# Pairwise field products summed over half tiles: quads of half fields, with additions on VectorE and by DMA

### What does this kernel compute?

```python
e = jnp.stack([tbl_f[ids[:, f]] for f in range(32)], axis=1)   # 1024 x 32 x 64
rows, cols = np.triu_indices(32, k=1)
p, q = e[:, rows, :], e[:, cols, :]
pij = jnp.einsum('bpe,dpe,bpd->bp', p, kernel, q)              # 1024 x 496
z = pij @ W.T + b                                              # 1024 x 256
h = jnp.concatenate([z, dense_ctx], axis=1)                    # 1024 x 272
h = jnp.maximum(h @ W_top1 + b_top1, 0.0)                      # 1024 x 512
h = jnp.maximum(h @ W_top2 + b_top2, 0.0)                      # 1024 x 256
y = h @ W_top3
```

### What does the change do?

All pieces are 256 rows wide. Where a step before multiplied the products of two pairs of fields, a "quad" step takes the four fields of a quad: the weights are laid out so that one unit gives the first 32 numbers of each of the four fields, and the second unit the other 32. The second operand, four half fields on 128 partitions, is copied from `pairs_sb` by DMAs on ScalarE's queue. The two halves of a group (two steps) stand beside each other in one buffer and may be added before they are summed: every fourth quad group of pieces 1 and 2 on VectorE, every quad group from the 94th of 128 on by an accumulating DMA on GpSimd's queue, the others not at all. An added group has four sum matmuls, one that isn't has eight. The 16 inner products within quads ("full", "lone") stay as they were, in groups of their own. In the first piece each pair is taken singly, and the first kernel loads wait for gathers.

```diff
+QUAD_STEPS = [[("quad", _m, _q)] for _at, _m in enumerate(PAIR_ORDER) for _q in QUAD_ORDER[:_at // 2]]
+GROUP_STEPS = 2
...
+GROUP_ORDER = _quads[:6] + _inners[:2] + _quads[6:26] + _inners[2:] + _quads[26:]
+GROUPS = len(GROUP_ORDER)
...
+DMA_FOLDS_FROM = 94
+FOLDED_BY = {}
+for _piece in range(PIECES):
+    for _g, (_kind, _k) in enumerate(GROUP_ORDER):
+        if _kind == "quads":
+            if GROUPS * _piece + _g >= DMA_FOLDS_FROM:
+                FOLDED_BY[_piece, _g] = "dma"
+            elif _piece > 0 and _k % 4 == 0:
+                FOLDED_BY[_piece, _g] = "dve"
...
+LAGS = {None: 3, "dve": 4, "dma": 8}
+BATCHES = [(piece, (g, g + 1)) for piece in range(PIECES) for g in range(0, GROUPS, 2)]
...
+GROUP_BUFFERS = 6
+GROUP_COLS = GROUP_STEPS * BANK_COLS
...
@@ sync
+            load_kernels(0)
+            for load in range(1, KERNEL_SLOTS):
+                sp.wait_ge(pair_gathered[load - 1], 16 * 2 * TILES_A_PIECE)
                 load_kernels(load)
...
@@ gpsimd, after its gathers
+            for piece, g in FOLDS["dma"]:
+                first, second = both_parts(piece, g)
+                pool.wait_ge(product_ready, GROUP_END[piece, g] + 1)
+                nc.gpsimd.dma_start(out=first, in_=second, accum_op=ALU.add
+                                    ).then_inc(fold_landed[buffer_of(piece, g)], 16)
...
@@ scalar, copy_take
+                nc.scalar.activation(pairs_sb[:, home, pairs[0]:pairs[-1] + 1, :],
+                                     flat_bank_pair(FILL_OF_TAKE[k])[:, 0:count * WIDTH].rearrange(
+                                         "p (m w) -> p m w", w=WIDTH), ACT.Copy).then_inc(take_copied, 1)
+                if pairs[0] % 2 == 0 and pairs[-1] > 1:
+                    act.wait_ge(take_copied, k + 1)
+                    for q in reversed(range(max(pairs[0] // 2, 1), pairs[-1] // 2 + 1)):
+                        for field in range(4):
+                            for part in range(2):
+                                row = EMB * (field % 2) + SPLIT * part
+                                nc.scalar.dma_start(quads_sb[SPLIT * field:SPLIT * (field + 1), home, q, part, :],
+                                                    pairs_sb[row:row + SPLIT, home, 2 * q + field // 2, :]
+                                                    ).then_inc(quad_ready[q], 16)
...
@@ vector
+            def fold(piece, g):
+                first, second = both_parts(piece, g)
+                dve.wait_ge(product_ready, GROUP_END[piece, g] + 1)
+                nc.vector.tensor_tensor(first, first, second, ALU.add).then_inc(group_folded, 1)
...
+                if i == 0 and batch_that_frees(piece, g) is not None:
+                    dve.wait_ge(batch_reduced, batch_that_frees(piece, g) + 1)
                 dve.wait_ge(filled, FILL_OF_STEP[k] + 1)
+                if kind == "quad":
+                    dve.wait_ge(quad_ready[n], 16 * 8 * (piece + 1))
+                    second = quads_sb[:, home, n, :, :].unsqueeze(2)
+                    nc.vector.tensor_tensor(quad_products(piece, g)[:, :, i, :, :], inner[:, :, :, :],
+                                            second.to_broadcast([P, 2, 2, WIDTH]), ALU.mult
+                                            ).then_inc(product_ready, 1)
...
+                if i == 0 and g > 0 and FOLDED_BY.get((piece, g - 1)) == "dve":
+                    fold(piece, g - 1)
...
@@ tensor
+            def reduce_quads(piece, g):
+                _, k = GROUP_ORDER[g]
+                tile, position = k // POSITIONS, k % POSITIONS
+                columns = quad_selector[:, 28 - 4 * position:60 - 4 * position]
+                by = FOLDED_BY.get((piece, g))
+                if by == "dve":
+                    pe.wait_ge(group_folded, FOLDS["dve"].index((piece, g)) + 1)
+                elif by == "dma":
+                    buffer = buffer_of(piece, g)
+                    landed = [group for group in FOLDS["dma"] if buffer_of(*group) == buffer].index((piece, g)) + 1
+                    pe.wait_ge(fold_landed[buffer], 16 * landed)
...
+                parts = 1 if by else 2
+                for part in range(parts):
+                    for s in range(4):
+                        last = matmul(sums_bank(tile)[32 * s:32 * s + 32, :], columns, quad_tile(piece, g, part, s),
+                                      start=tile < ROW_TILES - 1 and position == 0 and part == 0,
+                                      stop=part == parts - 1 and (position == POSITIONS - 1 or k == QUAD_GROUPS - 1),
+                                      tile_position=(0, 32 * s))
```

More of the change, by code:

```diff
@@ L15 @@
 H1_TILES, H2_TILES = H1_DIM // P, H2_DIM // P
+QUADS = FIELDS // 4
+SPLIT = EMB // 2
 PAIR_ORDER = tuple(range(FPAIRS - 1, -1, -1))
[L21 to L33, removed]
@@ L48 @@
-LOADS_A_PIECE = len(UNITS) // UNITS_A_LOAD
-LOADS = len(PIECES) * LOADS_A_PIECE
-LOAD_COLS = UNITS_A_LOAD * P
+QUAD_ORDER = tuple(range(QUADS - 1, -1, -1))
+WIDTH = 256
+PIECES = BATCH // WIDTH
+TILES_A_PIECE = WIDTH // P
+QUAD_STEPS = [[("quad", _m, _q)] for _at, _m in enumerate(PAIR_ORDER) for _q in QUAD_ORDER[:_at // 2]]
+INNER_STEPS = []
+for _half in (QUAD_ORDER[0:4], QUAD_ORDER[4:8]):
+    _twos = (_half[1::-1], _half[3:1:-1])
+    INNER_STEPS += [[("full", 2 * q, 2 * q + 1) for q in two] for two in _twos]
+    INNER_STEPS += [[("lone", 2 * q, 2 * q + 1) for q in two] for two in _twos]
@@ new lines, with group_steps @@
+GROUP_STEPS = 2
+QUAD_GROUPS = len(QUAD_STEPS) // GROUP_STEPS
+_quads = [("quads", k) for k in range(QUAD_GROUPS)]
+_inners = [("inners", k) for k in range(len(INNER_STEPS) // GROUP_STEPS)]
+GROUP_ORDER = _quads[:6] + _inners[:2] + _quads[6:26] + _inners[2:] + _quads[26:]
+GROUPS = len(GROUP_ORDER)
+def group_steps(g):
+    kind, k = GROUP_ORDER[g]
+    return (QUAD_STEPS if kind == "quads" else INNER_STEPS)[GROUP_STEPS * k:GROUP_STEPS * (k + 1)]
+PIECE_STEPS = [(g, i, units) for g in range(GROUPS) for i, units in enumerate(group_steps(g))]
@@ new lines @@
+STEPS = [(piece, *step) for piece in range(PIECES) for step in PIECE_STEPS]
+GROUP_END = {(step[0], step[1]): k for k, step in enumerate(STEPS)}
+POSITIONS = 8
+ROW_TILES = 4
+ROWS = ROW_TILES * P
+INNER_ROW = 4 * (QUAD_GROUPS - (ROW_TILES - 1) * POSITIONS)
+INNER_TILES = [(k, i) for k, units in enumerate(INNER_STEPS) for i in range(4 if units[0][0] == "full" else 2)]
+INNER_SERIAL = {tile: d for d, tile in enumerate(INNER_TILES)}
+DENSE_ROW = INNER_ROW + 2 * (len(INNER_TILES) // 4)
+DENSE_ROWS = 32 - DENSE_ROW
@@ L51, with quad_row, inner_row @@
+def quad_row(k, block, n):
+    return k // POSITIONS * P + 32 * block + 4 * (k % POSITIONS) + n
+def inner_row(tile, parity):
+    d = INNER_SERIAL[tile]
+    return (ROW_TILES - 1) * P + 32 * (d % 4) + INNER_ROW + 2 * (d // 4) + parity
+STEP_COLS = 2 * P
+STEPS_A_LOAD = 2
+LOAD_COLS = STEPS_A_LOAD * STEP_COLS
+LOADS_A_PIECE = len(PIECE_STEPS) // STEPS_A_LOAD
+LOADS = PIECES * LOADS_A_PIECE
 KERNEL_SLOTS = 8
-GATHER_SLOTS = 8
+GATHER_CELLS = 16
 BANK_PAIRS = 3
 BANK_COLS = 2 * HALF
[L57 to L65, removed]
@@ L69 @@
[L69 to L81, removed]
@@ new lines @@
+FOLDED_BY = {}
[6 more added lines that the diff above has]
+                FOLDED_BY[_piece, _g] = "dve"
+FOLDS = {engine: [group for group, by in FOLDED_BY.items() if by == engine] for engine in ("dve", "dma")}
+LAGS = {None: 3, "dve": 4, "dma": 8}
+BATCHES = [(piece, (g, g + 1)) for piece in range(PIECES) for g in range(0, GROUPS, 2)]
@@ new lines, with buffer_of, batch_that_frees @@
+BATCH_END = [GROUP_END[piece, groups[-1]] for piece, groups in BATCHES]
+REDUCE_AFTER = {}
+_after = 0
+for _b, (_piece, _groups) in enumerate(BATCHES):
+    _after = max(_after, BATCH_END[_b] + max(LAGS[FOLDED_BY.get((_piece, g))] for g in _groups))
+    REDUCE_AFTER.setdefault(min(_after, len(STEPS) - 1), []).append(_b)
+GROUP_BUFFERS = 6
+GROUP_COLS = GROUP_STEPS * BANK_COLS
+def buffer_of(piece, g):
+    return (GROUPS * piece + g) % GROUP_BUFFERS
+def batch_that_frees(piece, g):
+    old = GROUPS * piece + g - GROUP_BUFFERS
+    return old // 2 if old >= 0 else None
@@ L102, in step_pairs, with last_group_of_tile @@
+def last_group_of_tile(piece, tile):
+    if tile == ROW_TILES - 1:
+        g = GROUPS - 1
+    else:
+        g = GROUP_ORDER.index(("quads", POSITIONS * (tile + 1) - 1))
+    return GROUPS // 2 * piece + g // 2
 def step_pairs(k):
-    return {pair for u, _ in STEPS[k][2] for pair in UNITS[u][1:]}
+    pairs = set()
+    for kind, a, b in STEPS[k][3]:
+        pairs |= {a, 2 * b, 2 * b + 1} if kind == "quad" else {a, b}
+    return pairs
 def first_step(piece, m):
@@ L110, in last_step_of_load @@
 def last_step_of_load(load):
[L111 to L118, removed]
-TAKES = []
[L120 to L125, removed]
+    return STEPS_A_LOAD * (load + 1) - 1
+GATHERS = [(piece, m) for piece in range(PIECES) for m in PAIR_ORDER]
+TAKES = []
+for _piece in range(PIECES):
+    _count = 1 if _piece == 0 else BANK_COLS // WIDTH
```

(156 more changed lines are left out.)

206 lines of the change are left out of this document (71 added, 135 removed).

### What does the profiler show before the change?

The page is one execution under the profiler, slowest core; times in us unless marked ns, Lnnn a source line. Parts: engine busy times, 40 slices in busy tenths (PEclk is TensorE's granted clock), DMA queues, the critical chain, the costliest instruction groups (busy, mean ns, idle before and its releaser), DMA issues.

```text
span 457.2 us, 7737 instructions
## 1 busy us (share of the span) xinstructions
PE 430.1 (94%) x3312; PEld 222.1 (49%) x3312; DVE 303.4 (66%) x286; ACT 34.3 (8%) x55; POOL 241.9 (53%) x260
## 2 busy tenths in 40 slices
PE   0887999799999999999999999999999999999997
PEld 0545566577667767676633333333333333334443
DVE  0037566588878787888778878878788788870000
ACT  1020010000010000000100000000100000001213
POOL 5777777777567777777777777777400000000000
PEclk9999899999999999999999999999999999999999
DMA  7524343344434444445432222322211100000000
GB/s 260 127 52 120 77 115 99 84 124 127 121 98 121 107 129 109 123 119 128 113 72 73 72 50 72 77 71 75 61 47 51 42 23 1 1 0 0 1 0 0
DMA packets 24053, 35.94 MB, mean 79 GB/s; under 512 B 6322, under 2 KB 7090, under 8 KB 24020
## 3 DMA queue, kind: packets, MB, share of 16 engines
q1 hardware_dynamic: 15828, 27.05, 19.8%
q0 software_dynamic: 8192, 8.40, 9.9%
HBM read 35.43 MB, written 0.00 MB: 78 GB/s over the span
## 4 chain that ended last, share of the span: by engine, by line
PE 76%; POOL 15%; issue 5%; DMA 2%; DVE 1%; ACT 0%; DVEq 0%
PE banks L627 42%; PE row_sums L553 22%; POOL gathered L348 15%; PE banks L576 6%; PE banks L587 3%; PE banks L532 3%; DMA gathered<-in_tbl,ids_sb 2%; DMA ids_sb<-in_ids 0%; DVE products L461 0%; PE banks L599 0%; DVE products L467 0%; DVE products L469 0%; ACT fields L394 0%; DVEq L188 0%; DVE fields L478 0%
## 5 line engine op out<-in xcount | busy, mean ns | idle before, releaser
L348 POOL DMA_INDIRECT gathered<-in_tbl,ids_sb x256 | 241.7, 944 | 84.1 <-issue 75.0
L627 PE MATMUL banks<-fields,kernels 64*128 64x256 f32 (+1 forms) x1536 | 244.5, 460 | 4.5 <-DVE products L461 2.4
L627 PEld LDWEIGHTS banks<-fields,kernels 64*128 64x128 f32 x1536 | 140.4, 187 | 105.7 <-DVE products L455 40.7
L455 DVE TENSOR_TENSOR products<-banks,fields 128x1024 f32<-128x1024 f32 (+1 forms) x128 | 144.4, 1183 | 35.9 <-PE banks L627 35.9
L461 DVE TENSOR_TENSOR products<-banks,fields 128x1024 f32<-128x1024 f32 x116 | 134.8, 1215 | 50.0 <-PE banks L627 49.9
L553 PE MATMUL row_sums<-products,selector 128*32 128x256 f32 (+1 forms) x1488 | 120.3, 456 | 0.0
L553 PEld LDWEIGHTS row_sums<-products,selector 128*32 128x32 f32 x1488 | 42.1, 110 | 64.9 <-issue 32.0
L532 PE MATMUL banks<-identity_sb,gathered 128*128 128x128 f32 x128 | 19.9, 286 | 19.5 <-DMA gathered<-in_tbl,ids_sb 19.5
L363 ACT ACTIVATE fields<-banks 128x1024 f32<-128x1024 f32 (+1 forms) x25 | 17.8, 717 | 245.3 <-PE banks L532 245.3
L532 PEld LDWEIGHTS banks<-identity_sb,gathered 128*128 128x128 f32 x128 | 13.7, 142 | 31.4 <-issue 16.4
L576 PE MATMUL banks<-sums,w_head 128*128 128x512 f32 x64 | 27.9, 594 | 0.0
(11 more groups left out here) (18 smaller groups left out, 21.9 us busy)
## 6 DMA issues: line engine op xcount, KB each, us to landing
kernels<-in_kernel_stream SPq DMA_DIRECT2D x96, 256.0 KB, 2.7
gathered<-in_tbl,ids_sb POOLq DMA_INDIRECT x256
fields<-in_w_top SPq DMA_DIRECT2D x1, 512.0 KB, 3.7
fields<-in_w_rows SPq DMA_DIRECT2D x1, 512.0 KB, 4.6
w_top_sb<-in_w_top SPq DMA_DIRECT2D x1, 512.0 KB
ids_sb<-in_ids SPq DMA_DIRECT2D x1, 128.0 KB, 2.1
identity_sb<-in_identity SPq DMA_DIRECT2D x1, 64.0 KB, 4.2
sums<-in_dense_t SPq DMA_DIRECT2D x4, 16.0 KB
```

Of the source, the lines that this page charges most:

```text
L348: nc.gpsimd.indirect_dma_start(gathered[:, slot, t, EMB * odd:EMB * (odd + 1)], None, tables[field], bass.IndirectOffsetOnAxis(ap=ids_sb[: ...
L455: nc.vector.tensor_tensor(made, inner[:, 0, :, :], second, ALU.mult).then_inc(product_ready, 1)
L627: last = matmul(bank_pair(FILL_OF_STEP[k])[:, chunk, width * i:width * (i + 1)], kernels[rows, load % KERNEL_SLOTS, at:at + P], fields[row ...
```

### What were the times without the change?

| what | value |
|---|---|
| median of 3 runs | 461.46 us (460.73 to 462.01) |
| profiled execution, its own time | 459.14 us |
| its span in the trace | 457.2 us |
| TensorE (PE) busy | 430.1 us, 94% |
| VectorE (DVE) busy | 303.4 us, 66% |
| GpSimd (POOL) busy | 241.9 us, 53% |
| ScalarE (ACT) busy | 34.3 us, 8% |
| granted TensorE clock, mean | 0.996 of full speed |
| chain that ended last | PE 76%, POOL 15%, issue 5% |

### Faster or slower?

Run time went up by 6.0%.

The changed kernel takes 488.73 us (median of 4 runs, 488.42 to 490.1) against 461.13 us for the kernel before: a ratio of 1.0604, 95% interval 1.0588 to 1.0619. It is 27.6 us slower, where 444 us had been forecast.

A forecast was written before the change was run, and what follows sets the result against it. TensorE was to set the pace once the gathers are ahead, VectorE in the last piece. Halved sums -20.5, narrower steps -4.9, VectorE +3, piece starts +5 = -17.4 us, giving 444 us; 8 in 10 between 432 and 475 us.

The forecast's parts named there:

- the starts of the three later pieces: At each later piece's start VectorE waits for a transpose, a copy and eight small DMA copies: 5 us added.
- 30 additions by DMA: Sums of 30 groups halved by accumulating DMAs, each saving four 256-column matmuls, 0.47 us, all on the path.
- the banks' slack: At later pieces' starts, slack in the banks was to bring three waits of 2 us each down to 5 us.
- the strongest way to slower: DMA queues: if accumulations read both halves, 4.4 us a group, 30 groups some 59 us late, about 503 us; slower 0.28.
- the rival: Full DMA queues from the 30 accumulating transfers make the kernel slower, at about 503 us; slower in all 0.28.
- the sum's own case: The 30 groups' additions by DMA fit the queues and save 0.47 us each; total 444 us, faster 0.64.
- the 3.0 us at which the prediction saw its whole gain eaten up: Time per DMA-added group at which delay cancels the gain; every 0.1 us a group costs 3 us.
- 3 us for VectorE: Last piece: VectorE's 1.22 us a step becomes the limit, and additions use up spare time; 3 us less gain.
- The 4.9 us for narrower pieces: 512-column steps of 0.935 + 0.48 us become 256-column steps at 1.38 us: 128 x 0.04 = 4.9 us gained.
- left the first piece unchanged: The first piece was to stay tied to the gathers, with no term of its own in the sum.

### Why was the prediction wrong?

Two terms of the sum failed. The prediction gave 5 us to the starts of the three later pieces, which cost 30.9 us, and counted 14.1 us as gained by 30 additions by DMA, which lost 6.4 us. Together that is 46.4 us; the rest of the change came out about 2 us better than its terms, and the forecast of 444 us was missed by 44.7 us. (The parts are counted with the additions taken away first.)

**The main cause: ScalarE's queue at the start of each piece.** The prediction put the wait for transpose, copy and half-field copies at 2 us for each of three pieces, "less with the banks' slack: 5 us". It looked at the landing of the copies and not at the engine that issues them, and the banks gave no slack but were what ran out. One issue holds ScalarE's queue for 0.62 us; the four pairs that are transposed together ask for 16, so 10.2 us pass before ScalarE can copy the next four. Until then these occupy a pair of PSUM banks that the second step of the piece needs. In the trace of the changed kernel TensorE waits 7.9, 8.2 and 11.2 us for this copy at the three starts. With the first transposes of a piece made some eight steps earlier, and no addition by DMA, the kernel took 451.4 us; with the late transposes, and no addition by DMA, 482.3 us. The starts thus cost 30.9 us, more than the whole 27.6 us that the change lost. By the trace with late transposes and no addition by DMA, 24.2 us of it are the three waits, and 6.8 us the work right after them, which ran at the lower level of TensorE's clock (0.50 granted after the first of them). The Trainium skill, in "Perfetto Trace Analysis", section "What 'DMA-bound' means", counts the issuing engine's sequencer among the things that a DMA-bound kernel can be bound on; the trace agrees with its 10.17 us of uninterrupted issues, though here a compute engine's copy is what was held up.

**The second cause: additions by DMA.** The sum had 30 x 0.47 us as gained, and the prediction named full queues as the strongest way to slower. That mechanism is what happened in the last piece, so the rival held there and the sum's own case didn't. It was priced at 3.5 us for an addition and 0.88 us for a kernel load, 4.4 us a group; measured, from the shares of the queues, they are 2.66 and 0.86 us (23.9% of 486.6 us for 35.44 MB, 0.262 MB a load), 3.5 us a group, against VectorE's 2.43 us and beyond the 3.0 us at which the prediction saw its whole gain eaten up. In the changed kernel the queues are full over the last piece (share 0.95), and taking the additions away makes it 6.4 us faster, 482.3 us. With the starts repaired they cost 24.9 us (476.3 against 451.4 us), since then they also wait behind the gathers in GpSimd's program, once for 17.9 us. Twenty additions that no gather delays still gain nothing (454.4 us); ten spread out gain 3.1 us (448.3 us).

That an addition fills the queues twice as long as a copy of the same bytes was measured: 2.66 against 1.30 us. The Trainium skill, "Collectives: The Full Stack", section "The bandwidth ceiling: the fold count and why AG ≠ RS ≠ AR", says of reductions between cores that the addition is not what costs, but its two reads; these runs agree in the factor, and do not show which part of the DMA engine sets it. With the starts repaired and the 30 additions replaced by plain copies of the same bytes the kernel took 459.1 us, with the additions 476.3 us.

**What was right.** The engines' own times: a product 1217 ns on VectorE as before, four 256-column inner steps 3.65 us, an addition on VectorE 1215 ns (an estimate of 1.2 us). The gain of the rest of the change is there as well: with both costs out of the way it takes 451.4 us, 9.6 us less than before, with the 14 additions on VectorE and 256-column pieces throughout. For these two terms the sum had 14 x 0.47 + 4.9 = 11.5 us, less 3 us for VectorE. How the 9.6 us divide among them was not tried. The 4.9 us for narrower pieces rested on means over 230 to 425 us (0.935 + 0.48 us a step). The chain of the kernel before doesn't show them in the steady steps: four 512-column steps and their sums take 3.63 + 1.85 = 5.48 us, four of 256 columns 3.65 + 1.86 = 5.51 us. If the narrower pieces gained, it was elsewhere, so it is in part luck that the total came out near.

```profile
402.72 3.63 PE banks L627 x16
406.36 1.85 PE row_sums L553 x16
```

**Where the two causes overlap.** Stalls at the starts made the steps late, and so let the gathers end before TensorE came to the sums that need the first addition: in the changed kernel this addition is issued at 331.3 us, right after the last gather, while TensorE stands still at the third start. That is why repairing either cost alone brings only 12.5 us (the starts) or 6.4 us (the additions), and both 37.4 us. What each cost is worth thus depends on what is repaired first; the starts are worth more both as the only repair (12.5 against 6.4 us) and as the last one (30.9 against 24.9 us).

**Open.** The prediction left the first piece unchanged; it ends 3.2 us later in the profile. TensorE waits there 10.3 us for ScalarE's copies, and 9.6 us also with the later starts repaired, and the chain runs through the issues of ScalarE at 65 to 71 us, but nothing was run to separate this.

### What carries over to other kernels?

When DMAs are added to a compute engine's queue, count issues times issue time (here 16 x 0.64 us), and look at which of that engine's own instructions comes next and who waits for it. Look also at which buffers that instruction would free. Moving the burst to where nothing urgent follows was worth 31 us without touching the work (12.5 us while the thirty additions still filled the queues). Sums handed to DMAs must fit the queues beside the loads, an accumulation counted double, and the queue that issues them must be free by then: ten spaced additions gained where twenty and thirty in a row didn't.

### What did the runs show that was not expected?

- A 32-partition copy of 32 KB within SBUF holds ScalarE's queue for 0.61 us (224 issues, median 612 ns).
- A 512 KB addition by DMA takes 2.66 us of all sixteen DMA engines, a plain copy of it 1.30 us (both by the shares of the queues); when queued one behind the other, additions land after a median of 9.8 us (up to 13.4 us), when spaced, after 5.4 us.
- Removing one stall exposed another that it had covered: the wait for the first addition behind the gathers, 17.9 us.
- After the stalls the granted clock is low: 0.78 of full speed between 328.0 and 344.8 us in the changed kernel, as a mean of its 1.2 and 2.4 GHz levels, and 1.00 in pieces 1 and 2 once the starts were repaired. TensorE had stood still for 11.2 us in this stretch.
